# Moving one GpSimd addition of a transformer layer ahead of the normalization that it waited for

## The chip, the cores and the metric

The kernel runs on one core of a Trainium2 chip. The metric is the device time of one execution in microseconds (us), as a median over runs. Three runs of the kernel before took 1239.39, 1241.36 and 1247.84 us. Engines are called as in the profile: PE is TensorE (PEld its weight loads), DVE is VectorE, ACT is ScalarE, POOL is GpSimd and SP is SyncE, which issues most DMAs.

## The reference

The input is x of 4 batches by 2048 rows by 256 columns, in fp32. The layer has two parts.

```
x = x + attn(layernorm(x))        # attention part, below
x = x + moe(layernorm(x))         # gate from the batch's mean, 2 of 8 experts, gelu
attn(y):  xn = ln(y)
          q, k, v = xn @ wq + bq, xn @ wk + bk, xn @ wv + bv    # 16 heads of 16
          attention that is linear, with elu + 1, over the 16 heads of one row
          x1 = y + attention @ wo + bo
          h  = ln(x1)
          return x1 + gelu(h @ fc_w + fc_b) @ proj_w + proj_b
```

The line that matters here is the last one: the residual x1 is used twice, once through the second layer norm (h), and once as it is, added to the output of the MLP. The outer sum adds x as well.

## The kernel before

The 8192 rows are worked off in 16 tiles of 512 rows. A tile is laid out as 128 partitions by 4 by 256. There is no scheduler: the order of the work is written out by hand as lists of stages (FULL and HEAD, lines 49 to 52), and every engine walks the same lists (walk, from line 133) and runs its own part of each stage. A stage of iteration i works on tile i minus its entry in LAG (line 47), so that several tiles are in flight. HEAD stands where a batch begins in the mixture of experts; it has a stage G for the gate in addition. The middle of the program is a loop that is run twice, of one HEAD and three FULL iterations each. Ahead of it stand iterations without the expert stages (F1, F3, FX, F2), behind it three more with them.

Semaphore targets are computed from a table, INC (from line 72), which says how much each stage adds to each semaphore. The helper p.at gives the count that must have been reached.

These are the stages around the change, in the order in which an iteration has them:

- Y: DVE normalizes the tile of x into x1 (normed, line 632, four instructions of 128x256, from the normed(x1, ...) call), and then POOL adds the bias rows to x1 (line 452) and the MLP's bias rows to the tile's slot in x_sb (line 455).
- A2: PE multiplies the attention's output by w_o into two PSUM banks ps (line 1003). DVE adds them to x1 (line 741, two instructions of 128x512; each frees its bank by ps_free0 or ps_free1), takes mean and variance (lines 622, 626), and writes var2 (line 745). POOL raises it to the power -0.5 (line 458, 128x4) into rs and signals rstd_ready.
- F3, FX: the second expert. DVE adds it to acc (line 819, two instructions of 128x512 with two inputs from SBUF). FX loads a number of choice_i and branches, for a row of ties that these inputs don't have.
- R: DVE waits for rstd_ready and normalizes x1 into hn (line 632 again: four TENSOR_SCALAR of 128x256 from SBUF to SBUF, whose mean and reciprocal deviation are read per partition from mv and rs), and signals h_ready. POOL waits for h_ready and adds x1 to the slot of x_sb (line 464, 128x1024, both inputs in SBUF); it signals s_ready.
- F2: PE transposes acc into pt, DVE adds it to out_sb (line 836, one input from PSUM).
- B0, B9: DVE multiplies scores from PSUM by a mask (line 701).
- H: PE transposes hn into pt (line 858), ACT rounds (line 528), DVE takes the rest (line 724) and frees pt.
- JA: DVE adds the MLP's output in PSUM to the slot of x_sb (line 757). It waits for s_ready. So does Y of the next iteration, as that writes x1 again.

Iterations without F3, FX and F2 have R right behind A2 on DVE, and H needs nothing of DVE between R and its transposes but h_ready.

In the next iteration the stages M1 to M4 follow: the MLP (PE lines 960 and 946, ACT lines 541 and 542, DVE line 717, whose two inputs are both in SBUF) between the rounds of the attention. The first product of the MLP (line 960) needs the stage H.

Of the kernel before, what the change touches and what calls it, by code (L numbers as in the profile page):

```python
# [12 lines left out]
P = 128  # L13
# [7 lines left out]
XRING = 4  # L21
# [37 lines left out]
def rounds(name):  # L59

    out = {}
    for r in range(ROUNDS):
        c, b = {
            "pq_full0": (1, 0), "pq_free0": (1, 0), "pq_full1": (1, 0), "pq_free1": (1, 0), "rest_ready": (2, 0),
            "pt_free0": (0, r % 2 == 0), "pt_free1": (0, r % 2 == 1), "am_used": (0, 1),
            "ps_full0": (0, 2 * (r < ROUNDS - 1)), "ps_free0": (0, 2 * (r < ROUNDS - 1)),
            "ps_full1": (0, 2 * (r < ROUNDS - 1)), "ps_free1": (0, 2 * (r < ROUNDS - 1)),
            "nd_out": (0, 16 * (r == ROUNDS - 1)), "num_in": (0, 48 * (r == ROUNDS - 1)),
        }[name]
        out.update({f"B{r + 1}": int(b), f"C{r + 1}": c, f"M{r + 1}": int(b) + c})  # L70
    return out
# [24 lines left out]
    "kq_in0": {"K0": 192}, "kq_in1": {"K1": 192}, "v_in": {"VL": 32 * NQ},  # L96
    "nd_out": rounds("nd_out"), "num_in": rounds("num_in"),
    "attnT_ready": {"N": 1},
    "y_ready": {"Y": 1}, "yb_ready": {"Y": 1}, "s_ready": {"P": 1, "R": 1},
    "h_ready": {"R": 1}, "rest_ready": rounds("rest_ready"), "h_round": {"H": NC},  # L100
    "z_ready": {"Z": 1},
    "pool_ready": {"G": 1}, "logit_ready": {"G": 1}, "gexp_ready": {"G": 1}, "gate_ready": {"G": 1},
# [11 lines left out]
class Place:  # L114
# [6 lines left out]
    def at(self, name, more=0):  # L121

        value = self.base.get(name, 0) + more
        for index, rate in self.rates:
            if rate.get(name, 0):
                value = index * rate[name] + value
        return value
# [13 lines left out]
def walk(eng, run):  # L141

    base = total(["P"])

    def stages(names, i, rates):
        nonlocal base
        for s in names:
            run(Place(s, i, base, rates))
            base = plus(base, total([s]))

    def loop(lo, hi, names):
        nonlocal base
        rate = total(names)
        at = base
        with eng.Fori(0, hi - lo) as k:
            stages(names, k + lo, [(k, rate)])
        base = plus(at, rate, hi - lo)

    first = ["L", "DS", "D1", "X", "D2"]
    second = ["K0", "K1", "VL", "VT", "B0", "B9"]  # L160
    late = ["XS", "J2", "Z", "E"]
    last = ["XL", "F1", "F3", "FX", "F2"]

    def without(names, *out):
        return [s for s in names if s not in out]

    stages(["DS"], 0, [])
    stages(["L"], 1, [])
    stages(["D1", "W1", "X", "D2"], 0, [])
    stages(["DS", "D1", "VL", "K0", "K1", "X", "D2", "WS", "VT", "B0", "B9"], 1, [])  # L170
    stages([s.replace("M", "B") for s in without(FULL, "J7", "JA", *late, *last)], 2, [])
    stages(without(FULL, *late, *last), 3, [])
    loop(4, 7, without(FULL, *last))

    at, rate, head = base, total(FULL), total(HEAD)
    epoch = plus(head, rate, PER_BATCH - 1)
    with eng.Fori(0, 2) as e:
        stages(HEAD, e * PER_BATCH + 7, [(e, epoch)])
        with eng.Fori(0, PER_BATCH - 1) as k:
            stages(FULL, e * PER_BATCH + k + 8, [(e, epoch), (k, rate)])  # L180
    base = plus(at, epoch, 2)
    stages(HEAD, 15, [])
    stages(without(FULL, *first), 16, [])
    stages(without(FULL, *first, *second), 17, [])
    stages(["XS", "C1", "J2", "C2", "Z", "C3", "C4", "XL", "J7", "E", "F1", "F3", "FX", "F2", "JA"], 18, [])
    stages(["XS", "J2", "Z", "XL", "E", "G", "F1", "F3", "FX", "F2"], 19, [])
    loop(20, 23, last)


def build(nc, x, wqkv, wo, fcw, pjw, gw, ew, eb, cols, rows, ident_d, mask_d, out):  # L190
# [7 lines left out]
    with ctx:  # L198
        def sb(name, shape, dt=f32):
            return ctx.enter_context(nc.sbuf_tensor(name, shape, dt))  # L200
# [23 lines left out]
        x_sb = sb("x_sb", [P, XRING, SUB, D])  # L224
# [80 lines left out]
        def waiter(eng, own=False):  # L305

            def wait(name, value):
                if not isinstance(value, int) or value > 0:
                    eng.wait_ge(S[name], value)
                    if own and not isinstance(value, int):  # L310
                        eng.sem_inc(held, 1)
            return wait
# [103 lines left out]
        @block.gpsimd  # L416
        def _(pool):
            wait = waiter(pool)
            nc.gpsimd.memset(mhalf[:, :], -0.5).then_inc(const_done, 1)
            nc.gpsimd.memset(vd[:, :], 0.0).then_inc(const_done, 1)  # L420

            nc.gpsimd.memset(vb[:, :, :], 1.0).then_inc(const_done, 1)
            nc.gpsimd.memset(held_act[:, :], 0.0).then_inc(const_done, 1)
            nc.gpsimd.memset(zero[:, :], 0.0).then_inc(const_done, 1)
            for j in range(NQ):
                nc.gpsimd.memset(den_eps[32 * j:32 * (j + 1)], DEN_EPS).then_inc(const_done, 1)
                pool.wait_ge(const_done, 6 + 2 * j)
                nc.gpsimd.memset(den_eps[32 * j:32 * j + HD], 0.0).then_inc(const_done, 1)
            pool.wait_ge(const_done, 5 + 2 * NQ)
            pool.wait_ge(w_in[3], 16)  # L430


            pool.sem_inc(S["s_ready"], 1)
            pool.sem_inc(S["acc_ready"], 1)
            pool.sem_inc(S["out_stored"], 16)
            for name in ("x_mm", "x_ge", "x_sum"):
                pool.sem_inc(S[name], 1)
            pool.sem_inc(S["xw_in"], 16)
            pool.sem_inc(S["chosen_in"], 16)

            def rows_of(lo):
                return row[:, lo:lo + D].unsqueeze(1).broadcast_to([P, SUB, D])

            def run(p):
                at = p.at
                if p.stage == "DS":
                    wait("var_ready", at("var_ready", 1))
                    nc.gpsimd.tensor_tensor(rs1[:, p.t % RING], var2[:, :, :],
                                            mhalf[:, :].rearrange("p (a s) -> p a s", a=2), ALU.pow).then_inc(S["rstd_ready"], 1)
                if p.stage == "Y":  # L450
                    wait("y_ready", at("y_ready", 1))
                    nc.gpsimd.tensor_tensor(x1[:, :, :], x1[:, :, :], rows_of(0), ALU.add).then_inc(S["yb_ready"], 1)

                    slot = x_sb[:, p.t % XRING]
                    nc.gpsimd.tensor_tensor(slot, slot, rows_of(D), ALU.add).then_inc(S["pool_chain"], 1)
                if p.stage == "A2":
                    wait("var_ready", at("var_ready", 1))
                    nc.gpsimd.tensor_tensor(rs[:, :], var2[:, 0], mhalf[:, 0:SUB], ALU.pow).then_inc(S["rstd_ready"], 1)  # L458
                if p.stage == "R":
                    slot = x_sb[:, p.t % XRING]  # L460
                    wait("h_ready", at("h_ready", 1))
                    wait("pool_chain", at("pool_chain"))
                    pool.sem_inc(held, 1)
                    nc.gpsimd.tensor_tensor(slot, slot, x1[:, :, :], ALU.add).then_inc(S["s_ready"], 1)
                if p.stage == "J2":
                    wait("varz_ready", at("varz_ready", 1))
                    nc.gpsimd.tensor_tensor(rsz[:, :], varz[:, :], mhalf[:, 0:SUB], ALU.pow).then_inc(S["rstdz_ready"], 1)

            walk(pool, run)


# [626 lines left out]
```

## Time and profile before

| | |
|---|---|
| median of 3 runs | 1241.36 us |
| the profiled execution's own time | 1239.39 us |
| its span (first to last instruction) | 1237.6 us |
| around the span | 1.8 us |
| PE busy | 1066.6 us, 86% |
| DVE busy | 764.4 us, 62% |
| ACT busy | 531.6 us, 43% |
| POOL busy | 188.8 us, 15% |
| POOL's additions at line 464 | 16, 2.37 us each |

The profile is one execution. A row of the timeline gives the start in us, the length in us, the engine, the line and what it writes and reads; xN means that N instructions in a row are merged into one, and the brackets hold the idle time ahead of it and what ended that. The length of merged instructions runs from the start of the first to the end of the last; DVE's instructions overlap a little at their ends. The chain of work that ended last is followed backwards from the end of the program and tells which instructions set the time.

### The profile page before, as it was taken

What the parts mean: (1) busy time and instruction counts of PE and PEld (TensorE: products, weight loads), DVE (VectorE), ACT (ScalarE), POOL (GpSimd) and SP (SyncE); (2) the same over time, 40 slices, a digit from 0 to 9 for tenths busy, and PEclk for the clock granted to TensorE, in tenths of its full rate; (3) what the DMA queues carried; (4) which work ended last, traced back from release to release, by engine and by line L of the source; (5) the groups of instructions that cost most, each with busy time, mean ns of one, the idle gap of its engine ahead of it and who ended that gap; (6) DMA issues with size and microseconds to landing.
All of it is one profiled execution on the core that took longest, in us unless ns stands there. A gap on an engine that the chain in (4) does not pass through costs nothing.

```text
span 1237.6 us, 21652 instructions
## 1 busy us (share of the span) xinstructions
PE 1066.6 (86%) x7112; PEld 789.4 (64%) x7112; DVE 764.4 (62%) x1692; ACT 531.6 (43%) x835; POOL 188.8 (15%) x113
## 2 busy tenths in 40 slices
PE   5646897979797999999997999999998988896856
PEld 3434766767675858576765858576766766675623
DVE  2465646665757686666756586766757684645333
ACT  2413353545444444536353454636364553241322
POOL 1020303021121212120201212120303021121000
PEclk9858898989797989999898999999899999896969
DMA  4984928384847675575737476575838586221023
GB/s 166 182 175 120 162 91 182 104 176 120 167 129 151 142 159 142 146 165 140 178 110 185 116 162 157 140 157 151 174 115 184 150 183 141 60 78 51 9 67 111
DMA packets 242516, 170.17 MB, mean 138 GB/s; under 512 B 177040, under 2 KB 218256, under 8 KB 240144
## 3 DMA queue, kind: packets, MB, share of 16 engines
q1 hardware_dynamic: 235792, 158.80, 55.1%
q10 hardware_dynamic: 6656, 10.50, 2.4%
q8 instruction: 39, 0.64, 0.3%
q14 instruction: 29, 0.24, 0.1%
HBM read 93.75 MB, written 75.50 MB: 137 GB/s over the span
## 4 chain that ended last, share of the span: by engine, by line
PE 50%; DVE 21%; issue 11%; ACT 8%; DMA 7%; DVEq 1%; SPq 1%; POOL 1%; ACTq 0%; POOLq 0%
PE pq L960 14%; PE pj L946 11%; PE ps L923 8%; PE pq L870 5%; PE pt L932 5%; DVE nd L728 4%; DMA nd<-scratch_nd 3%; DMA scratch_nd<-ot 3%; DVE am L701 3%; PE pt L858 2%; ACT am L514 2%; DVE nd L729 2%; DVE hn L632 2%; DVE stat L622 2%; DVE x L741 1%
## 5 line engine op out<-in xcount | busy, mean ns | idle before, releaser
L717 DVE TENSOR_TENSOR hidden<-xhT,hidden 128x512 fp32r<-128x512 f32 x128 | 103.1, 806 | 208.4 <-ACT hidden L542 208.4
L960 PE MATMUL pq<-hT,w_fc 128*128 128x512 f32 x768 | 222.1, 428 | 8.3 <-issue 4.4
L541 ACT ACTIVATE xhT<-pq,col 128x512 f32<-128x512 f32 x128 | 88.1, 688 | 311.9 <-PE pq L960 311.8
L946 PE MATMUL pj<-w_pj,hidden 128*128 128x256 f32 x1536 | 213.7, 288 | 0.7 <-DVE hidden L717 0.7
L946 PEld LDWEIGHTS pj<-w_pj,hidden 128*128 128x128 f32 x1536 | 191.6, 189 | 13.5 <-issue 3.0
L923 PE MATMUL ps<-kq 48*128 48x128 f32 x1024 | 155.3, 434 | 31.6 <-DVE am L701 18.8
L923 PEld LDWEIGHTS ps<-kq 48*128 48x128 f32 x1024 | 133.8, 329 | 66.6 <-issue 35.6
L701 DVE TENSOR_TENSOR am<-ps,mask 128x512 f32<-128x512 f32 x256 | 163.9, 681 | 15.6 <-PE ps L923 15.3
L960 PEld LDWEIGHTS pq<-hT,w_fc 128*128 128x128 f32 x768 | 147.0, 204 | 39.7 <-issue 6.9
L870 PE MATMUL pq<-zT,w_e 128*128 (+1 forms) x256 | 117.3, 605 | 9.9 <-DMA b_e<-in_eb 7.4
L458 POOL TENSOR_TENSOR rs<-var,mhalf 128x4 f32<-128x4 f32 x16 | 18.6, 1162 | 567.8 <-DVE var L745 567.8
L548 ACT ACTIVATE ot<-pt,den_eps 128x512 f32<-128x512 f32 x64 | 78.6, 1228 | 33.5 <-PE pt L932 33.3
L870 PEld LDWEIGHTS pq<-zT,w_e 128*128 128x128 f32 x256 | 47.8, 194 | 62.1 <-issue 53.0
L542 ACT ACTIVATE hidden<-pq,col 128x512 fp32r<-128x512 f32 x128 | 87.1, 681 | 0.0
L932 PE MATMUL pt<-am,vb 128*32 128x128 f32 x2048 | 77.8, 298 | 9.2 <-DVE am L701 8.7
L932 PEld LDWEIGHTS pt<-am,vb 128*32 128x32 f32 x2048 | 59.0, 119 | 36.6 <-issue 30.4
L1003 PE MATMUL ps<-w_o,hT 128*128 128x256 f32 x384 | 59.2, 316 | 24.1 <-DVE hT L731 18.8
L728 DVE RECIPROCAL nd<-nd 128x512 f32<-128x512 f32 x16 | 53.6, 3349 | 39.4 <-DMA nd<-scratch_nd 39.4
L1003 PEld LDWEIGHTS ps<-w_o,hT 128*128 128x128 f32 x384 | 53.4, 211 | 33.2 <-DVE hT L731 21.2
L905 PE MATMUL pq<-xhT,w_qkv 128*128 128x512 f32 x128 | 61.2, 623 | 4.7 <-ACT xhT L485 1.8
L813 DVE TENSOR_SCALAR acc<-feat_v,gtop 128x512 f32<-128x512 f32 x32 | 15.6, 486 | 77.5 <-ACT feat_v L579 77.3
L905 PE MATMUL ps<-xhT,w_qkv 128*128 128x512 f32 x128 | 57.5, 592 | 0.0
(115 smaller groups left out, 1291.1 us busy)
## 6 DMA issues: line engine op xcount, KB each, us to landing
kq<-scratch_q SPq DMA_DIRECT2D x192, 128.0 KB, 3.6
kq<-scratch_k SPq DMA_DIRECT2D x192, 128.0 KB, 4.6
scratch_q<-hidden SPq DMA_DIRECT2D x32, 512.0 KB, 4.6
scratch_k<-hidden SPq DMA_DIRECT2D x32, 512.0 KB, 6.1
scratch_nd<-ot SPq DMA_DIRECT2D x16, 1024.0 KB, 3.9
nd<-scratch_nd SPq DMA_DIRECT2D x48, 256.0 KB, 3.4
x_sb<-in_x SPq DMA_DIRECT2D x16, 512.0 KB, 4.8
scratch_v<-feat_v ACTq DMA_DIRECT2D x16, 512.0 KB, 2.8
```

The lines of the kernel that those rows point to most:

```text
L541: nc.scalar.activation(gelub[:, u], pq[u][:, :], ACT.Gelu, bias=b_fc[:, m:m + 1])
L542: nc.scalar.activation(hidden[:, m % SLOTS, 0], pq[u][:, :], ACT.Gelu, bias=b_fc[:, m:m + 1]).then_inc(S[f"pq_free{u}"], 1)
L701: nc.vector.tensor_tensor(am[:, 2 * b + h].rearrange("p (g n) -> p g n", n=P), ps[b][:, :].rearrange("p (g n) -> p g n", n=P), mask[:, :]. ...
L717: nc.vector.tensor_tensor(hidden[:, m % SLOTS, 1], gelub[:, u], hidden[:, m % SLOTS, 0].bitcast(f32), ALU.subtract).then_inc(S["rest_ready ...
L728: link(nc.vector.reciprocal(den, den))
L870: last = nc.tensor.matmul(pq[m][:, :], w[:, c, P * m:P * (m + 1)], zT[:, p.t % RING, c], start=(c == 0), stop=(c == NC - 1))
L905: last = nc.tensor.matmul(bank[:, :], w_qkv[:, j // NC, c, P * (j % NC):P * (j % NC + 1)], xhT[:, c], start=(c == 0), stop=(c == NC - 1))
L923: last = nc.tensor.matmul(ps[j // 2][:, P * g:P * (g + 1)], group(kd, j, g), group(qd, j, g), start=True, stop=True)
L932: last = nc.tensor.matmul(pt[r % 2][32 * j:32 * j + 32, P * g:P * (g + 1)], vb[:, GG * j + RG * r + g], am[:, j, P * g:P * (g + 1)], start ...
L946: last = nc.tensor.matmul(pj[u][:, D * s:D * (s + 1)], hidden[:, m % SLOTS, a, lo:lo + P], w_pj[:, b, m], start=(m == 0 and n == 0 and s = ...
L960: last = nc.tensor.matmul(pq[m % 2][:, :], w_fc[:, b, c, P * m:P * (m + 1)], hT[:, a, c], start=(n == 0), stop=(n == len(order) - 1))
L1003: last = nc.tensor.matmul(ps[u][:, D * s:D * (s + 1)], attnT[:, a, c, lo:lo + P], w_o[:, b, c], start=(c == 0 and n == 0), stop=(c == NC - ...
```

## The change

POOL's addition of x1 to the slot of x_sb moves from the stage R to the stage A2. It stands directly behind the power that computes rs, and it no longer waits for h_ready. In its place it waits for ps_free0 and ps_free1 with the counts of this stage, which say that DVE's two additions into x1 are done. The wait for pool_chain and the increment of the semaphore held stay as they were. In the table INC the increment of s_ready moves from R to A2. Nothing else changes, and no other engine has another instruction or another wait.

```diff
-    "y_ready": {"Y": 1}, "yb_ready": {"Y": 1}, "s_ready": {"P": 1, "R": 1},
+    "y_ready": {"Y": 1}, "yb_ready": {"Y": 1}, "s_ready": {"P": 1, "A2": 1},
...
                 if p.stage == "A2":
+                    slot = x_sb[:, p.t % XRING]
                     wait("var_ready", at("var_ready", 1))
                     nc.gpsimd.tensor_tensor(rs[:, :], var2[:, 0], mhalf[:, 0:SUB], ALU.pow).then_inc(S["rstd_ready"], 1)
-                if p.stage == "R":
-                    slot = x_sb[:, p.t % XRING]
-                    wait("h_ready", at("h_ready", 1))
+                    for b in range(2):
+                        wait(f"ps_free{b}", at(f"ps_free{b}", 1))
                     wait("pool_chain", at("pool_chain"))
                     pool.sem_inc(held, 1)
                     nc.gpsimd.tensor_tensor(slot, slot, x1[:, :, :], ALU.add).then_inc(S["s_ready"], 1)
```

On POOL, this is the piece of the difference for a FULL iteration inside the loop (the power for DS, the power for A2, the addition). Lines 458 and 459 are the same instruction, one line further down in the changed kernel.

```order
 L448 TENSOR_TENSOR rs<-var,mhalf 128x8
 L309 ISA
-L458 TENSOR_TENSOR rs<-var,mhalf 128x4 [waits var_ready]
-L464 TENSOR_TENSOR x_sb<-x_sb,x 128x1024 [waits h_ready,pool_chain]
+L459 TENSOR_TENSOR rs<-var,mhalf 128x4 [waits var_ready]
+L309 ISA
+L464 TENSOR_TENSOR x_sb<-x_sb,x 128x1024 [waits pool_chain,ps_free0,ps_free1]
 L179 REGISTER_ALU
```

The order of POOL's instructions is the same; what moved is the release of the addition, from the end of DVE's stage R to the end of DVE's additions into x1. The new L309 is one more small increment that goes with a wait inside a loop.

On DVE nothing moved. This is what stands there in iteration 15, from the variance of A2 to the first stage behind R.

```order
L745 TENSOR_SCALAR var<-mv 128x4 [waits dve_chain]
L819 SCALAR_TENSOR_TENSOR acc<-xhT,gtop,acc 128x512 [waits acc_ready,pq_free0]
L819 SCALAR_TENSOR_TENSOR acc<-xhT,gtop,acc 128x512 [waits acc_ready,pq_free1]
L320 TENSOR_LOAD choice_i
L320 ISA x2
L823 COMPARE_AND_BRANCH
```

```order
L632 TENSOR_SCALAR hn<-x,mv,rs 128x256 [waits lo_ready,rstd_ready]
L632 TENSOR_SCALAR hn<-x,mv,rs 128x256 x3
L836 TENSOR_TENSOR out_sb<-pt,out_sb 128x512 [waits pt_full0,x2_in]
L836 TENSOR_TENSOR out_sb<-pt,out_sb 128x512 [waits pt_full1]
L701 TENSOR_TENSOR am<-ps,mask 128x512 [waits ps_full0,f_ready]
```

POOL's addition stood beside the last three of these rows; now it is free to run from the power on, beside the second L819 and the four L632.

## Rows read from the trace of the kernel before

**Rows 1.** The chain that ended last, in order of time, 866.9 to 872.5 us: start, length, what.
```profile
867.66 0.70 DVE hn L632 x2
...
869.01 1.96 PE pt L858 x8
```
**Rows 2.** Timeline of POOL and DVE, 860 to 874 us.
```profile
864.33 1.01 POOL L458 TENSOR_TENSOR rs<-var,mhalf 128x4 f32<-128x4 f32 x1 [34.68 <-DVE var L745]
868.57 2.37 POOL L464 TENSOR_TENSOR x_sb<-x_sb,x 128x1024 f32 x1 [3.23 <-DVE hn L632]
...
864.37 1.54 DVE L819 SCALAR_TENSOR_TENSOR acc<-xhT,gtop,acc 128x512 f32<-128x512 f32 x2
866.98 1.38 DVE L632 TENSOR_SCALAR hn<-x,mv,rs 128x256 f32<-128x256 f32 x4 [1.07 <-issue]
```
**Rows 3.** Timeline of POOL and DVE, 886 to 892 us.
```profile
886.33 2.79 POOL L452 TENSOR_TENSOR x<-x,row 128x1024 f32<-128x1024 f32 x1 [0.69 <-DVE x L632]
889.06 2.41 POOL L455 TENSOR_TENSOR x_sb<-x_sb,row 128x1024 f32 x1
...
886.16 0.68 DVE L717 TENSOR_TENSOR hidden<-xhT,hidden 128x512 fp32r<-128x512 f32 x1
890.09 1.93 DVE L717 TENSOR_TENSOR hidden<-xhT,hidden 128x512 fp32r<-128x512 f32 x1 [2.05 <-ACT hidden L542]
```
**Rows 4.** Groups by line and shape: count, busy us, mean ns.
```profile
L729 DVE TENSOR_TENSOR nd<-nd 128x1024 f32<-128x1024 f32 x16 | 19.6, 1224 | 0.6
L669 DVE TENSOR_SCALAR zT<-zT,col 128x1024 f32<-128x1024 f32 x2 | 1.4, 749 | 0.0
L632 DVE TENSOR_SCALAR hn<-x,mv,rs 128x256 f32<-128x256 f32 x64 | 22.1, 408 | 14.5 <-POOL rs L458 7.6 <-issue 7.0
```
**Rows 5.** Timeline: powers of POOL beside line 632 on DVE, 884 and 950 us.
```profile
884.59 1.05 POOL L467 TENSOR_TENSOR rsz<-varz,mhalf 128x4 f32<-128x4 f32 x1 [13.65 <-DVE varz L764]
884.87 1.38 DVE L632 TENSOR_SCALAR x<-x_sb,mv,rs 128x256 f32 x4 [0.36 <-issue]
...
950.62 1.25 POOL L467 TENSOR_TENSOR rsz<-varz,mhalf 128x4 f32<-128x4 f32 x1 [11.79 <-DVE varz L764]
950.45 1.38 DVE L632 TENSOR_SCALAR x<-x_sb,mv,rs 128x256 f32<-128x256 f32 x4
```
**Rows 6.** Timeline: the first of the five iterations without F3, on POOL and DVE.
```profile
124.25 1.01 POOL L458 TENSOR_TENSOR rs<-var,mhalf 128x4 f32<-128x4 f32 x1 [33.79 <-DVE var L745]
125.29 1.38 DVE L632 TENSOR_SCALAR hn<-x,mv,rs 128x256 f32<-128x256 f32 x4 [1.12 <-POOL rs L458]
```
**Rows 7.** Timeline: the first and the last of the five with a late power.
```profile
452.15 1.56 POOL L458 TENSOR_TENSOR rs<-var,mhalf 128x4 f32<-128x4 f32 x1 [36.98 <-DVE var L745]
454.62 1.38 DVE L632 TENSOR_SCALAR hn<-x,mv,rs 128x256 f32<-128x256 f32 x4 [0.98 <-POOL rs L458]
...
1128.21 1.46 POOL L458 TENSOR_TENSOR rs<-var,mhalf 128x4 f32<-128x4 f32 x1 [38.76 <-DVE var L745]
1129.43 0.75 DVE L819 SCALAR_TENSOR_TENSOR acc<-xhT,gtop,acc 128x512 f32<-128x512 f32 x1 [0.64 <-ACT xhT L579]
1130.45 1.38 DVE L632 TENSOR_SCALAR hn<-x,mv,rs 128x256 f32<-128x256 f32 x4 [0.26 <-issue]
```
**Rows 8.** Timeline of PE: transposes and first MLP product behind R, in two iterations.
```profile
869.01 1.94 PE L858 MATMUL pt<-ident,hn 128*128 128x128 f32 x8 [0.71 <-DVE out_sb L836]
872.36 2.93 PE L960 MATMUL pq<-hT,w_fc 128*128 128x512 f32 x6 [0.24 <-DVE hT L724]
...
936.90 1.25 PE L858 MATMUL pt<-ident,hn 128*128 128x128 f32 x8 [0.72 <-DVE out_sb L836]
939.98 1.63 PE L960 MATMUL pq<-hT,w_fc 128*128 128x512 f32 x6
```
**Rows 9.** Stretches of an iteration: PE, PEld, DVE, ACT, POOL busy; granted clock, DMA.
```profile
731.00:797.00 66.00, 62.80 (x443) 46.41 (x441) 46.44 (x101) 33.52 (x53) 12.34 (x7) 1.00 0.64 149
797.00:864.00 67.00, 64.13 (x438) 47.59 (x439) 45.71 (x98) 33.15 (x52) 11.18 (x6) 0.95 0.64 151
```

## The prediction

> **What bounds the kernel now.** I read the chain of work that ended last first. It runs through one string of dependences in each of the 16 iterations: R on DVE (hn, line 632), then PE's transposes (line 858) [rows 1]. Behind them come the rest of hn on DVE (line 724) and the first product of the MLP (line 960), whose brackets name those releasers: 869.01 waited for DVE's line 836, which stands right behind R, and 872.36 for line 724 [rows 8]. So a delay of R is a delay of all that follows. I then looked at POOL. Its addition (line 464) takes 2.37 us and starts at 868.57, when R is over (866.98 + 1.38 = 868.36) [rows 2]. It is on no chain, and nobody waits for it: the next user of its result is JA, with B0, H and B9 between, and Y is in the next iteration. So the wait for h_ready cost nothing, and to take it away gains nothing directly. What can change is what stands beside the addition.
>
> **What runs beside it before and after.** Before, DVE's lines 836, 701 and 724 run beside it, each with one input in PSUM. After, the addition can start when the power (line 459) ends, at 864.33 + 1.01 = 865.34 here [rows 2]. All that it waits for was ready earlier: the power itself needed statistics of the same x1. It then stands beside the second half of the two L819 (864.37 to 865.91) and beside R. The question is therefore whether GpSimd's addition and these DVE instructions get in each other's way.
>
> **What the trace shows of this.** Line 717 has two inputs in SBUF. It takes 0.68 us at 886.16 and 1.93 us at 890.09, where POOL's line 455 is under way until 889.06 + 2.41 = 891.47; it ends at 892.02, so 0.55 after POOL. That is as if it had started 0.13 before POOL's end (0.68 - 0.55) [rows 3]. The other way round, POOL's line 452 starts 0.17 into line 717, takes 2.79 instead of 2.37, and ends at 889.12, which is 2.28 after line 717's end at 886.84 [rows 3]. So whoever is first keeps the other out, nearly to its own end.
>
> Does this hold for line 632, with one input? Its rate says so. DVE takes 1224 ns for 1024 elements with two inputs, but 749 ns for 1024 with one from SBUF [rows 4]; four times 256 elements, that is 768 more than line 632's 256, add 341 ns to its 408 ns, 0.44 ns each, where the two-input form cannot be under some 1 ns each. So it moves two elements at a time, and needs what the two-input forms need. More directly: the power at 950.62 starts 0.17 us after a line 632 and takes 1.25 us; the one at 884.59 starts ahead of line 632 and takes 1.05 [rows 5]. It was held for 0.2 us.
>
> One thing in these rows speaks the other way. The power at 884.59 runs until 885.64, and line 632 starts inside it at 884.87 and takes its 1.38 us as ever [rows 5]. The Trainium skill (SBUF — State Buffer, Who interferes with whom) has it that whoever issues first gets the shared pair of ports for the whole instruction and the other fully blocks. By that, line 632 would not use the shared pair at all, and the sum below would be zero: the first rival. But line 819, of the kind with two inputs that is held up in rows 3, also ran beside a power unhindered (1.54 us for two, within 864.33 to 865.34) [rows 2]. A power has 4 elements a partition against 1024 of the addition; I take it that it touches memory only briefly, and that an addition does so for all its 2.37 us.
>
> **The sum.** Durations are those of the profiled execution (1239.39 us, 2.0 below the median of 1241.36).
>
> - Five iterations without F3. R starts 0.03 us behind the power: 125.29 against 124.25 + 1.01 = 125.26 [rows 6]. POOL's queue holds the addition right behind the power, so it is first or nearly so, and ends at 127.63. R then goes as if started at 127.50, and ends 2.21 late. If the first of R's four gets in first, the addition comes between it and the second, as the power at 950.62 did, and the last ends as late. 5 x 2.21 = 11.0 us. The bounds are 0 (all four pass first) and 2.37.
> - Six with F3 and an early power. The addition is issued at 865.34, in the second L819, and by rows 3 ends 2.28 after it: 865.91 + 2.28 = 868.19. R starts as if at 868.06 instead of 866.98: 1.08 late. DVE's 1.07 us of issue between L819 and R, for the branch of FX [rows 2], hides the rest. 6 x 1.08 = 6.5 us. The bounds are 0 and 2.42 (below).
> - Five with a late power, the first at 452.15 and the last at 1128.21. The power ends at 453.71, the addition at 456.08, R goes from 455.95 instead of 454.62: 1.33. At the end the second L819 runs to 1129.43 + 0.75 = 1130.18, the addition to 1132.46, R from 1132.33 instead of 1130.45: 1.88 [rows 7]. The three between come to 1.6, 1.9 and 1.9 by the same working. Together 8.6 us, with 0 below and 5 x 2.4 above.
> - The waits for ps_free and the added increment cost nothing: POOL goes through them while the power runs, and even 0.1 us later the addition still meets R. POOL has nothing queued behind it before the power of J2, for which it sat idle 13.65 us [rows 5]. The addition no longer stands beside lines 836, 701 and 724, but these were not stretched by it (line 724 read from PSUM): gain 0.
> - The clock. Behind R, PE does the transposes in 1.94 us and the first product in 2.93 us in one iteration, 1.25 and 1.63 in another [rows 8]; the stretches show a mean granted clock of 0.95 and 1.00, so the slow one is at 1.2 GHz for a part, the fast one at 2.4 GHz throughout [rows 9]. A fall costs 0.69 + 1.30 = 2.0 us. By the length of line 858's eight transposes, five of the 16 were spared before, the one at 936.90 among them [rows 8]. PE now idles 1 to 2 us longer ahead of them. Between 0 and 5 falls more (0 to 10 us), and a shift could also spare some; I take one, 2.0 us.
>
> 26.1 + 2.0 = 28.1 us, and 1239.4 + 28.1 = 1267.5 us. PE has no slack in which this could vanish: it stands still until R is done, and is busy nearly throughout from there to the next such place.
>
> **The rivals.**
>
> *No conflict on line 632.* Then R is as before, and only the second L819 could matter, which is first anyway. 0 us, 1240 to 1242, no change. For it: the unhindered start at 884.87. Against: its rate, and the 0.2 us at 950.62.
>
> *R passes in one piece.* Where R and the addition come at the same moment (the five of rows 6), DVE's four instructions overlap at their ends and might not let POOL in. Then only the other eleven pay: 6.5 + 8.6 = 15.1, 1254.5 us. Against: the power got in between at 950.62.
>
> *The addition takes the place of the second L819.* If it comes first at 865.34, it ends at 867.71, and L819 ends 867.71 - 0.13 + 0.75 = 868.33 instead of 865.91: 2.42 late in the six, 8.0 us more, and with the clock down in all five spared iterations (+8) 1283 us at most, 1275 as its middle. Against: L819 starts some 0.19 us before the addition, and in rows 3 a lead of 0.17 was enough.
>
> *Faster.* The only thing that could give time back is the clock: a shifted iteration may be spared its fall, 2.0 us each, 11 such places. It decides only if R is not held (rival one) and at least seven are spared: 1239.4 - 14 = 1225 us. Nothing in the profile makes PE idle less, so I give this little.
>
> **How the numbers follow.** The forecast has 0.72, no conflict 0.07, R in one piece 0.10, the second L819 displaced 0.08, faster 0.03. The range of 8 in 10 starts between no conflict and R in one piece, at 1250, and goes to 1280, with the displaced L819 nearly whole. A measurement can tell about 1% from no change, so 12 us. Slower by more than that: the forecast, R in one piece (15 us, just over) and the displaced L819, 0.89 with a little taken off; within 1%: 0.08; faster 0.03.
>
> **What would show it.** In the profile of the changed kernel, the addition must start within 0.1 us of the power's end. In iterations with F3 and an early power it must last about 2.8 us, and 2.37 in the others. One of R's four instructions must be stretched, so that R from its start to its end takes 3.6 us without F3 and 2.5 with an early power, against 1.38. The transposes of line 858 must begin later against the power by the same amount. PE's low-clock stretches behind R should be as many as before or a few more. I am wrong if R still takes 1.38 us, if R is late but the iteration is not longer, or if line 819 is stretched as well.

## The result, and the profile after

The changed kernel takes 1271.72 us in the median of six runs (1269.28 to 1273.82), the kernel before, beside it, 1242.57 us (1239.39 to 1247.84, six runs). The ratio is 1.0233, with a 95% interval of 1.0206 to 1.0262: 29 us slower. The profiled execution of the changed kernel took 1265.84 us with a span of 1264.0, so 26.4 us more than that of before.

The page of the changed kernel, busy time and chain by engine:

```profile
PE 1078.5 (85%) x7112; PEld 797.4 (63%) x7112; DVE 787.7 (62%) x1692; ACT 531.5 (42%) x835; POOL 191.8 (15%) x113
...
PE 47%; issue 24%; DVE 17%; ACT 6%; DMA 2%; POOL 1%; DVEq 1%; ACTq 0%; SPq 0%; POOLq 0%
```

The number of instructions is what it was. DVE is 23.3 us busier (787.7 against 764.4), PE 11.9 us. Both are told apart by the groups by line and shape. The first row answers to the last of [rows 4]:

```profile
L632 DVE TENSOR_SCALAR hn<-x,mv,rs 128x256 f32<-128x256 f32 x64 | 45.2, 766 | 14.6 <-POOL rs L459 7.6 <-issue 7.0
...
L960 PE MATMUL pq<-hT,w_fc 128*128 128x512 f32 x768 | 226.8, 435 | 9.1 <-DVE hT L724 4.9 <-issue 4.2
...
L858 PE MATMUL pt<-ident,hn 128*128 128x128 f32 x128 | 30.6, 418 | 47.0 <-DVE hn L632 27.1 <-DVE out_sb L836 20.0
...
L923 PE MATMUL ps<-kq 48*128 48x128 f32 x1024 | 155.3, 435 | 27.1 <-DVE am L701 15.2 <-DVE x L741 11.8
...
L1003 PE MATMUL ps<-w_o,hT 128*128 128x256 f32 x384 | 59.5, 316 | 19.6 <-DVE hT L731 16.1 <-issue 3.5
```

In the kernel before, the four groups of PE read:

```profile
L960 PE MATMUL pq<-hT,w_fc 128*128 128x512 f32 x768 | 222.1, 428 | 8.3 <-issue 4.4 <-DVE hT L724 3.9
...
L858 PE MATMUL pt<-ident,hn 128*128 128x128 f32 x128 | 27.4, 380 | 23.9 <-DVE hn L632 17.0 <-DVE out_sb L836 6.7
...
L923 PE MATMUL ps<-kq 48*128 48x128 f32 x1024 | 155.3, 434 | 31.6 <-DVE am L701 18.8 <-DVE x L741 12.7
...
L1003 PE MATMUL ps<-w_o,hT 128*128 128x256 f32 x384 | 59.2, 316 | 24.1 <-DVE hT L731 18.8 <-issue 5.4
```

R's 64 instructions take 45.2 us instead of 22.1, 23.1 us more. PE's idle time ahead of the transposes that wait for them rises from 23.9 to 47.0 us, by the same 23.1. The transposes and the first MLP products take 3.2 and 4.7 us more, without one instruction more, and PE as a whole 11.9. Against this stands a part that came back: ahead of the scores (line 923) and of the product with w_o (line 1003), PE idles 4.5 us less in each. So the 26.4 us are 23.1 and 11.9 more, 9.0 less, and 0.4 elsewhere.

Where R loses the time is seen in the timeline of POOL and DVE. First an iteration without F3 (it answers to [rows 6]), then one with an early power [rows 2], then the last one [rows 7]:

```profile
123.80 1.01 POOL L459 TENSOR_TENSOR rs<-var,mhalf 128x4 f32<-128x4 f32 x1 [32.09 <-DVE var L745]
124.78 2.34 POOL L464 TENSOR_TENSOR x_sb<-x_sb,x 128x1024 f32<-128x1024 f32 x1
...
124.84 3.39 DVE L632 TENSOR_SCALAR hn<-x,mv,rs 128x256 f32<-128x256 f32 x4 [1.12 <-POOL rs L459]
...
882.14 1.01 POOL L459 TENSOR_TENSOR rs<-var,mhalf 128x4 f32<-128x4 f32 x1 [34.68 <-DVE var L745]
883.12 2.83 POOL L464 TENSOR_TENSOR x_sb<-x_sb,x 128x1024 f32 x1
...
882.18 1.54 DVE L819 SCALAR_TENSOR_TENSOR acc<-xhT,gtop,acc 128x512 f32<-128x512 f32 x2
884.83 2.24 DVE L632 TENSOR_SCALAR hn<-x,mv,rs 128x256 f32<-128x256 f32 x4 [1.10 <-issue]
...
1155.03 2.82 POOL L464 TENSOR_TENSOR x_sb<-x_sb,x 128x1024 f32<-128x1024 f32 x1
...
1155.90 3.07 DVE L632 TENSOR_SCALAR hn<-x,mv,rs 128x256 f32<-128x256 f32 x4 [0.26 <-issue]
```

The addition starts at the power's end to within 0.03 us. Without F3, R takes 3.39 us instead of 1.38, so 2.01 more. At 882 us the addition meets the second line 819, is itself held (2.83 instead of 2.37 us), and R takes 2.24. In the last iteration it takes 3.07. The start of R against the power is where it was, to within 0.04 us; what grows is its length.

On PE behind it, 869.01 of [rows 8] has become 887.72:

```profile
887.72 1.93 PE L858 MATMUL pt<-ident,hn 128*128 128x128 f32 x8 [1.61 <-DVE out_sb L836]
```

The idle time in the bracket was 0.71 us and is 1.61. The clock is read in stretches of one iteration each. First the iteration of 864 us and the one behind it, before the change:

```profile
864.00:932.00 68.00, 64.81 (x443) 48.12 (x442) 46.47 (x101) 33.48 (x53) 11.48 (x6) 0.95 0.65 151
932.00:1000.00 68.00, 63.14 (x445) 46.69 (x444) 49.28 (x122) 32.87 (x54) 11.78 (x6) 1.00 0.73 168
```

The same two in the changed kernel:

```profile
882.00:951.00 69.00, 64.92 (x442) 48.04 (x441) 47.35 (x101) 33.37 (x53) 11.95 (x7) 0.95 0.63 149
951.00:1021.00 70.00, 64.80 (x443) 48.08 (x443) 50.15 (x121) 32.75 (x53) 12.16 (x6) 0.95 0.68 162
```

The mean granted clock of the first is 0.95 in both kernels, and PE's busy time, the first number behind the length, grows by 0.11 us. From the start of its power to that of the next, the iteration is 0.92 us longer (68.80 against 67.88), about R's 0.86. In the second the granted clock was 1.00 and is 0.95: PE is busy 1.66 us longer, and the iteration is 2.23 us longer (70.32 against 68.09), where R accounts for 0.89. Over the whole program the mean granted clock is 0.894, where it was 0.915.

### The profile page after: what moved, and what is told of

It reads as the page before. It is cut to its first block, busy times and chain, and to the rows that moved or that the text cites. A ratio compares the mean times of both kernels' runs of the same rounds, so it can differ in the third digit from the quotient of the medians.

```text
span 1264.0 us, 21679 instructions
## 1 busy us (share of the span) xinstructions
PE 1078.5 (85%) x7112; PEld 797.4 (63%) x7112; DVE 787.7 (62%) x1692; ACT 531.5 (42%) x835; POOL 191.8 (15%) x113
## 4 chain that ended last, share of the span: by engine, by line
PE 47%; issue 24%; DVE 17%; ACT 6%; DMA 2%; POOL 1%; DVEq 1%; ACTq 0%; SPq 0%; POOLq 0%
PE pq L960 13%; PE pj L946 10%; PE ps L923 7%; PE pq L870 5%; PE pt L932 5%; PE pt L858 3%; DVE nd L728 3%; DVE am L701 2%; DVE hn L632 2%; DVE stat L622 1%; DVE acc L819 1%; ACT am L514 1%; DVE nd L729 1%; ACT hidden L542 1%; PE pq L905 1%
## 5 line engine op out<-in xcount | busy, mean ns | idle before, releaser
L960 PE MATMUL pq<-hT,w_fc 128*128 128x512 f32 x768 | 226.8, 435 | 9.1 <-DVE hT L724 4.9
L960 PEld LDWEIGHTS pq<-hT,w_fc 128*128 128x128 f32 x768 | 149.8, 208 | 41.6 <-issue 7.7
L932 PE MATMUL pt<-am,vb 128*32 128x128 f32 x2048 | 81.1, 307 | 9.6 <-DVE am L701 9.3
L728 DVE RECIPROCAL nd<-nd 128x512 f32<-128x512 f32 x16 | 53.6, 3350 | 33.8 <-DMA nd<-scratch_nd 33.8
L858 PE MATMUL pt<-ident,hn 128*128 128x128 f32 x128 | 30.6, 418 | 47.0 <-DVE hn L632 27.1
L813 DVE TENSOR_SCALAR acc<-feat_v,gtop 128x512 f32<-128x512 f32 x32 | 15.6, 486 | 76.9 <-ACT feat_v L579 76.6
```

The costliest lines, as they stand in the source:

```text
L728: link(nc.vector.reciprocal(den, den))
L932: last = nc.tensor.matmul(pt[r % 2][32 * j:32 * j + 32, P * g:P * (g + 1)], vb[:, GG * j + RG * r + g], am[:, j, P * g:P * (g + 1)], start ...
L960: last = nc.tensor.matmul(pq[m % 2][:, :], w_fc[:, b, c, P * m:P * (m + 1)], hT[:, a, c], start=(n == 0), stop=(n == len(order) - 1))
```

## The experiments

Every kernel of one group below ran on the same chip with the kernel before between them, and a ratio is to those runs.

**The two kinds of iteration apart.** The addition is early only in one kind. The list of stages tells an iteration with F3 from one without.

```diff
+                if p.stage == ("A2" if not p.expert else "R"):
                     slot = x_sb[:, p.t % XRING]
-                    for b in range(2):
-                        wait(f"ps_free{b}", at(f"ps_free{b}", 1))
+                    if p.stage == "A2":
+                        for b in range(2):
+                            wait(f"ps_free{b}", at(f"ps_free{b}", 1))
+                    else:
+                        wait("h_ready", at("h_ready", 1))
```

For the first run:

> The addition is early (in A2) only in the five iterations without F3, and in R as before in the other eleven. Port theory: each of the five holds R up by 2.0 us (R ends 3.43 us after the power there, 1.42 before), so 10 us in all; with a clock fall or two more, and some of it hidden where the next attention waits for its DMA, 1249 to 1255 us against 1242.6 before. Rival, the eleven with F3 carry the loss: within 3 us of before. Rival, R passes in one piece where both come at once: 0.

Measured: 1251.52 us against 1239.73, ratio 1.0098 (1.0069 to 1.0126). R's 64 instructions take 32.1 us, 10.0 more than before, five times 2.0.

The second has `p.expert` in place of `not p.expert`:

> The addition is early only in the eleven iterations with F3. Port theory: R is held up by 0.9 us in six and by 1.2 to 1.8 us in five (in the profile of the changed kernel), so 13.3 us, with the clock's share 1256 to 1262 us, and this and the run before together should give the whole 29 us of the change. Rival, the loss is in the iterations without F3: within 3 us of before.

Measured: 1259.03 us, ratio 1.0138 (1.0092 to 1.0184), 19.3 us by the medians. Together the two lose 11.8 + 19.3 = 31.1 us, the whole change 29; the second, from four runs, can be anything from 11 to 23 us by its interval. So both kinds pay, about in the proportion of the sum. The groups of the two runs:

```profile
L638 DVE TENSOR_SCALAR hn<-x,mv,rs 128x256 f32<-128x256 f32 x64 | 32.1, 564 | 14.6 <-POOL rs L460 7.6 <-issue 7.0
```

```profile
L638 DVE TENSOR_SCALAR hn<-x,mv,rs 128x256 f32<-128x256 f32 x64 | 31.8, 557 | 14.1 <-POOL rs L460 7.6 <-issue 6.5
```

The second is 9.7 us above before where 13.3 were expected. The timeline of that run, on POOL and DVE, shows where the rest is:

```profile
1083.46 2.34 POOL L470 TENSOR_TENSOR x_sb<-x_sb,x 128x1024 f32<-128x1024 f32 x1
...
1083.49 2.86 DVE L825 SCALAR_TENSOR_TENSOR acc<-xhT,gtop,acc 128x512 f32<-128x512 f32 x1 [0.88 <-ACT xhT L585]
1086.27 1.37 DVE L638 TENSOR_SCALAR hn<-x,mv,rs 128x256 f32<-128x256 f32 x4
```

Here the addition started 0.03 us ahead of the second product for acc (line 825 there, 819 in the kernel before) and held that one, for 2.86 us instead of 0.75; R behind it took 1.37. So the third rival of the prediction does happen, in the last two iterations of this run, where ScalarE delivered late. In the other one both start at 1151.82, and the product takes 2.89 us. With these two, 4.2 us, DVE is held for 13.9 us in all. In the profile of the change it happened in none of its eleven places: there line 819 was always first.

**A quarter of the addition.** It leaves out the residual for three quarters of the rows.

```diff
-                    nc.gpsimd.tensor_tensor(slot, slot, x1[:, :, :], ALU.add).then_inc(S["s_ready"], 1)
+                    nc.gpsimd.tensor_tensor(slot[:, 0:1], slot[:, 0:1], x1[:, 0:1], ALU.add).then_inc(S["s_ready"], 1)
```

> The change as it is, but the early addition covers only the first of the four 128x256 parts of the tile (the residual x1 is left out for three quarters of the rows). Port theory: the addition takes some 0.65 us instead of 2.37; without F3, R is held by 0.3 to 0.4 us, with F3 not at all but for two or three places; 2 to 4 us in all, 1243 to 1248 us. Rival, what costs is the earlier waits, the added increment or a later clock rise and not the addition's length: still 1265 us or more.

Measured: 1242.50 us, ratio 1.0016 (0.9991 to 1.0041), which is no difference that the runs can tell. By the medians it is 2.8 us, within the 2 to 4 expected (the time itself is just under the range given, as the kernel before ran at 1239.7 here). Every wait and increment of the change is in it. Within the 5 us that the interval leaves open, what costs is thus neither the new waits nor the earlier point by itself but the length of the addition. R's group:

```profile
L632 DVE TENSOR_SCALAR hn<-x,mv,rs 128x256 f32<-128x256 f32 x64 | 24.3, 441 | 14.6 <-POOL rs L459 7.6 <-issue 7.0
```

2.2 us above before: 0.39 us in each of the five places without F3, where 0.3 to 0.4 had been expected, and 0.06 to 0.12 us in each of the last three.

**An addition on other memory.** The kernel before keeps its own addition in R, and another of the same size is put where the change has it. It reads only the row of biases and writes xhat, which nothing uses then.

```diff
                     nc.gpsimd.tensor_tensor(rs[:, :], var2[:, 0], mhalf[:, 0:SUB], ALU.pow).then_inc(S["rstd_ready"], 1)
+                    nc.gpsimd.tensor_tensor(xhat[:, :, :], rows_of(0), rows_of(D), ALU.add)
```

> The kernel before, its own addition where it was, and one more GpSimd addition of 128x1024 right behind the power in A2, which reads only the bias rows and writes xhat, which is idle then. It shares no tile with R. Port theory: R is held up just as in the change, 1265 to 1275 us. Rival, the two collide because both read x1 (the same addresses): at most 3 us above before.

Measured: 1270.83 us, ratio 1.0242 (1.0194 to 1.0290). On POOL and DVE:

```profile
123.92 2.34 POOL L459 TENSOR_TENSOR xhat<-row 128x1024 f32<-128x1024 f32 x1
...
123.98 3.39 DVE L633 TENSOR_SCALAR hn<-x,mv,rs 128x256 f32<-128x256 f32 x4 [1.12 <-POOL rs L458]
```

R takes the same 3.39 us as in the change, though it shares no byte with this addition. So the two do not collide over the tile x1. What is left, by argument, is something that both engines use on their way to SBUF; the next pair of runs says which forms need it.

**R outside its two-at-a-time mode.** That the plain form moves two elements at a time, and the form with an accumulator output doesn't, is argued from the rates: an element more costs 0.44 ns in the plain form [rows 4], and the other form takes 0.13 us more for the same 256 elements (below), which is 0.50 ns more for each. In the changed kernel and in the kernel before, R's four instructions get an accumulator output. The values of hn are other ones by this form.

```diff
-                    normed(hn, x1, lambda s: mv[:, s, 0:1], lambda s: rs[:, s:s + 1]).then_inc(S["h_ready"], 1)
+                    for s in range(SUB):
+                        last = nc.vector.tensor_scalar(hn[:, s], x1[:, s], mv[:, s, 0:1], rs[:, s:s + 1], ALU.subtract, ALU.mult,
+                                                       accum_out=sums[:, s:s + 1])
+                    last.then_inc(S["h_ready"], 1)
```

The kernel before with this R:

> The kernel before with R's four instructions given an accumulator output, which should take them out of the mode that moves two elements at a time; hn may hold other values than it should by this form. Each should take some 0.13 us more for its 256 elements and some more for the accumulator, so R 0.6 to 1.5 us longer in 16 places: 1250 to 1265 us. It is the partner of the next run and tells little alone.

Measured: 1253.90 us against 1240.02, ratio 1.0110 (1.0087 to 1.0133). The changed kernel with it:

> The changed kernel with the same R as in the run before (values of hn as there). Theory that R and the addition collide because R uses the second port in its two-at-a-time mode: with R out of that mode, the addition beside it costs nothing, so this and the run before agree within 4 us, and R takes the same length in both profiles. Rival, any DVE instruction that reads SBUF waits for the addition whatever its mode: 23 to 30 us above the run before.

Measured: 1256.20 us, ratio 1.0120 (1.0093 to 1.0148). The two differ by 2.3 us, which four runs of each can't tell from nothing, where the change itself costs 29. R's groups, first without and then with the early addition:

```profile
L751 DVE TENSOR_SCALAR_CACHE_REDUCE hn<-x,mv,rs 128x256 f32<-128x256 f32 x64 | 30.7, 536 | 14.2 <-issue 7.2 <-POOL rs L459 7.0
```

```profile
L751 DVE TENSOR_SCALAR_CACHE_REDUCE hn<-x,mv,rs 128x256 f32<-128x256 f32 x64 | 30.7, 535 | 13.6 <-POOL rs L460 7.0 <-issue 6.6
```

536 and 535 ns: this form is not held at all, in the same place, with the same addition under way beside it (POOL from 125.80 for 2.35 us, DVE from 125.86):

```profile
125.80 2.35 POOL L465 TENSOR_TENSOR x_sb<-x_sb,x 128x1024 f32<-128x1024 f32 x1
...
125.86 0.54 DVE L751 TENSOR_SCALAR_CACHE_REDUCE hn<-x,mv,rs 128x256 f32<-128x256 f32 x1 [1.12 <-POOL rs L460]
```

Beside the early addition, the slower form of R (536 against 408 ns each when alone) makes the faster kernel, at a ratio of 1.0120 to before against 1.0233. This is the sharpest of the runs: what decides is the form of DVE's instruction. Of two forms that read the same tile x1 from SBUF, the plain one is held and the one with an accumulator output isn't. The addition is not free in this run either. In its last two iterations it comes first and holds the second product for acc (line 823 there), as in the run with F3:

```profile
1078.99 2.33 POOL L465 TENSOR_TENSOR x_sb<-x_sb,x 128x1024 f32<-128x1024 f32 x1
1079.02 2.85 DVE L823 SCALAR_TENSOR_TENSOR acc<-xhT,gtop,acc 128x512 f32<-128x512 f32 x1 [0.88 <-ACT xhT L580]
```

Line 823 is 4.2 us busier there than in the partner run (28.3 against 24.1), and the two profiled executions differ by 3.7 us (1259.3 and 1255.6).

**Looking for a better place for another addition.** Before as after, POOL's addition of the bias rows in Y holds line 717, as 890.09 in [rows 3] shows. If that is so, it should gain to move it. First to the stage N, beside DVE's reciprocal.

```diff
-    "pool_chain": {"Y": 1},
+    "pool_chain": {"N": 1},
...
+                if p.stage == "N":
                     slot = x_sb[:, p.t % XRING]
+                    wait("num_in", at("num_in"))
                     nc.gpsimd.tensor_tensor(slot, slot, rows_of(D), ALU.add).then_inc(S["pool_chain"], 1)
```

> The kernel before, with another addition of GpSimd moved: that of the bias rows to the slot of x_sb goes from Y, where it holds up line 717 by about 1.2 us in 13 iterations, to the stage N, beside DVE's reciprocal (3.35 us, one input). Port theory: the reciprocal isn't held, line 717 keeps 0.69 us, the gain is what of the 1.2 us lay on the chain, up to 13 x 1.2 = 16 us: 1224 to 1236 us. Rival, the stall of line 717 is hidden behind PE's other work: within 3 us of before. Rival, the reciprocal is held by the addition: up to 2.2 us a place, slower than before.

Measured: 1250.26 us, ratio 1.0102 (1.0054 to 1.0149), slower. None of the three expectations had the cause. Line 717 was freed (702 ns in the mean, 806 before), and the reciprocal was not held. But num_in arrives before DVE is through with F1, and the addition catches line 813 (815 here), a TENSOR_SCALAR with one tile from SBUF, of the same form as R's; that it too moves two elements at a time is argued from its 0.49 us for 512 elements, where line 717 with two inputs takes 0.68:

```profile
854.31 2.35 POOL L457 TENSOR_TENSOR x_sb<-x_sb,row 128x1024 f32 x1 [18.23 <-DMA nd<-scratch_nd]
...
852.88 0.49 DVE L815 TENSOR_SCALAR acc<-feat_v,gtop 128x512 f32<-128x512 f32 x1 [4.93 <-ACT feat_v L581]
854.59 2.35 DVE L815 TENSOR_SCALAR acc<-feat_v,gtop 128x512 f32<-128x512 f32 x1 [1.23 <-ACT feat_v L581]
856.87 3.34 DVE L730 RECIPROCAL nd<-nd 128x512 f32<-128x512 f32 x1
```

0.49 us became 2.35, and the reciprocal stands behind it. Over the run, line 815 takes 25.3 us where 813 took 15.6, 9.7 more, and the run lost 10.2 by the medians. It is the mistake of the change once more, made by me.

So a further version also waits for acc_ready, until line 813 is through:

```diff
                     wait("num_in", at("num_in"))
+                    wait("acc_ready", at("acc_ready"))
```

> The addition of the bias rows in N, as two runs ago, but it also waits for acc_ready, that is until DVE's two products for acc (line 813, one input in SBUF) are through; it then stands beside the reciprocal alone. Port theory: no DVE instruction is held by it, line 717 stays at 0.70 us, line 813 at 0.49, the additions in Y, R and JA are as before or free. If the stall of line 717 is on the chain, 1224 to 1230 us; if PE hides most of it, 1233 to 1238 us, about as the run with both additions in R. Rival, moving this addition into N costs by itself: 1245 us or more, as there.

Measured: 1238.46 us against 1239.59, ratio 0.9979 (0.9955 to 1.0003), no difference that can be told, and just above the range given for a stall that PE hides (1233 to 1238). The addition now runs beside the reciprocal, and neither is held:

```profile
849.33 2.35 POOL L458 TENSOR_TENSOR x_sb<-x_sb,row 128x1024 f32 x1 [19.24 <-DVE acc L816]
...
849.00 3.34 DVE L731 RECIPROCAL nd<-nd 128x512 f32<-128x512 f32 x1
```

And with both additions in R, behind h_ready, where the one of the bias rows is taken out of Y:

```diff
-    "pool_chain": {"Y": 1},
+    "pool_chain": {"R": 1},
...
                     wait("h_ready", at("h_ready", 1))
-                    wait("pool_chain", at("pool_chain"))
+                    nc.gpsimd.tensor_tensor(slot, slot, rows_of(D), ALU.add).then_inc(S["pool_chain"], 1)
+                    wait("pool_chain", at("pool_chain", 1))
```

> The same addition of the bias rows moved to R, behind the wait for h_ready and ahead of the addition of x1. Both then stand beside instructions with one input in PSUM, but end 4.7 us behind R, about when JA needs the sum. Port theory: line 717 is free as in the run before, JA is late by 0 to 0.5 us: 1226 to 1238 us. Rival, the stall of line 717 is hidden: within 3 us of before or slower.

Measured: 1235.23 us against 1240.02, ratio 0.9961 (0.9937 to 0.9985), the only version that is faster than the kernel before, by 5 us, and by the medians 36 us faster than the change, though these two did not run side by side. Here JA is late, by 0.57 us in this iteration:

```profile
869.56 1.29 DVE L756 TENSOR_TENSOR x_sb<-pj,x_sb 128x512 f32<-128x512 f32 x2 [0.57 <-POOL x_sb L463]
```

Line 717 (716 here) in the groups of this run:

```profile
L716 DVE TENSOR_TENSOR hidden<-xhT,hidden 128x512 fp32r<-128x512 f32 x128 | 89.9, 702 | 203.5 <-ACT hidden L541 202.9
```

13 us of DVE's time were won in both versions (103.1 to 89.9 and 89.8 us), and by the medians 1 and 5 came through (at most 8 by the interval). The intervals of the two overlap, so which of them is better stays open. That PE's queue of MLP work covers the stall of line 717 fits what the two show, but no run tests it by itself.

## Why the prediction came true, and which of its terms were off

The forecast was 1267.5 us and slower, in the range 1250 to 1280; measured are 1271.7. The loss was put at 28.1 us and is 29.1 between the medians. The other 3.2 us come from the start of the sum: the profiled execution of before, at 1239.4, is that much below the later median of 1242.6. By the steps:

- **The wait that was removed cost nothing.** Right. Nobody waits for line 464 in either profile, and with a quarter of the addition, where all the rest of the change is in place, no difference to before can be told.
- **The addition starts at the power's end.** Right to 0.03 us (124.78 against 123.80 + 1.01).
- **Line 632 needs what the addition holds.** Right, and the place where it could have failed, as it was argued from a rate and from 0.2 us on one power. The run on other memory and the pair with an accumulator output now show it directly.
- **The first rival, no conflict.** It was drawn from a rule of the Trainium skill (SBUF — State Buffer, Who interferes with whom) by which the pair of ports is kept for a whole instruction. For additions of 128x1024 this is what the traces show, nearly to the instruction's end. Powers of 128x4 don't keep line 632 out for their 1.0 us, in this kernel before and after. So the rows of a tiny instruction say little about a large one.
- **R in one piece.** It was given 0.10 and did not happen: in all 16 places of the change R was late. It could not in the five without F3, where the addition had a lead of 0.06 us on R.
- **The size of R's delay.** Forecast 2.21, 1.08 and 1.33 to 1.88 us in the three kinds, 26.1 in all. Measured 2.01, 0.86 to 0.90 and 1.17 to 1.77, 23.1 in all. The mis-sized term is the point from which R goes on. I had taken 0.13 us before POOL's end from line 717. It is 0.27: R ends at 124.84 + 3.39 = 128.23, less 1.38 gives 126.85, and the addition ended at 127.12. That is 0.14 us in each of 16 places, 2.2 us of the 3.0 that the sum was too high. The addition was to last 2.37 us in the five with a late power; in the last two of them it was held too and took 2.77 and 2.82.
- **The clock.** Forecast one fall more, 2.0 us. This was too small. Before, five of the 16 groups of transposes took 1.25 us or less and in three the first six matmuls of the product took 1.63 to 1.66; after, one group of transposes took 1.38 us, all others 1.80 or more, and no such six under 2.90. So nearly all that had been spared was lost: the transposes and the first products take 3.2 + 4.7 = 7.9 us more, and PE as a whole 11.9. That this is the clock's is argued from these rows and from the two stretches above, where PE's busy time grew with the fall from 1.00 to 0.95 and hardly where the clock stayed; no run could hold the clock fixed.
- **"PE has no slack in which this could vanish."** Wrong. PE's idle time ahead of lines 923 and 1003, 55.7 us before, fell by 9.0. DVE's reciprocal (line 728), which stands on the way to line 1003, waits 39.4 us for its DMA before and 33.8 after: where PE stands still for a transfer, being late costs less. Which of the two delays went into these waits, R's or the clock's, the traces don't separate.
- **The displaced product of L819.** It was priced at 2.42 us a place and given 0.08. In the change it happened nowhere. In the run with the early addition only beside F3 it happened twice, once at 2.86 - 0.75 = 2.11 us, and twice in the changed kernel with the accumulator output. The lead of 0.19 us that I had read for the second product holds where ScalarE is early, not at the end.

So three misses offset each other, in the profiled executions: 3.0 us too much on R, 9.9 too little on PE's slower work (11.9 against 2.0), and 9.0 for the waits that shrank, which stood at nothing in the sum. That the loss came out within 1 us by the medians is luck to that extent; the main term, 23.1 of 26.4 us, is not.

## What to carry to other kernels

Before an operation is moved to GpSimd's free time, look at which DVE instructions it will stand beside, and in what form. In this kernel, beside an addition of 128x1024 that came first, instructions with two inputs in SBUF, and a tensor_scalar from SBUF to SBUF that moves two elements at a time, were held until GpSimd was nearly through; those with one input in PSUM, the reciprocal and the form with an accumulator output were not. A wait that costs nothing can be the very thing that keeps two engines apart. And an operation that is off every chain, on an engine that is busy for 15% of the time, can still cost 2% of a kernel, since the chain runs through the neighbour that it blocks.

## What was not expected of the hardware

- R is four instructions, and only the first is held (2.42 us without F3). Each of the other three takes its 0.40 us. R's excess of 2.01 us is the addition's 2.34, less its lead of 0.06 and less 0.27, as DVE ends as if it had started that much before the addition's end. Why it can is not shown.
- A lead of 0.03 us is enough to win. At 883 us the second line 819 was 0.15 us ahead (882.97 against 883.12), and the addition was stretched to 2.83 us; at 1083.46 in the other run the addition was 0.03 us ahead, and the product was stretched to 2.86. Where both are recorded at the same time, at 1151.82 in that run, the addition also won: it took 2.34 us and the product 2.89.
